# Graph network kernel: the attention loop's edge side runs one step later behind its normalisation, with a changed SyncE order

## What was changed

From the normalisation of the gathered rows on, every edge stage of ScalarE, TensorE and VectorE handles the tile that it handled one step earlier before (s - 3 becomes s - 4, and so on), and the loop has one step more. The cast, the transpose and the store of the types stay where they were. The gather ring has seven buffers instead of six and the ring of transposed types five instead of four. In SyncE's step the load of the mask of tile s - 4 moves from the front to behind the store of the type row of tile s - 3 and the store of the gathered edge rows of tile s - 2.

```diff
@@ -791,14 +791,14 @@
...
             ls, clear = phase_sems("att_")
-            RX, RM, RN, RO, RB = 6, 4, 6, 5, 6
+            RX, RM, RN, RO, RB, TR = 7, 4, 6, 5, 6, 5
             xsd = lb("xsd", [P, RX, 2, RW], F32)
...
             typeb = lb("typeb", [P, 2, P], BF16)
-            typesT = lb("typesT", [P, 4, P], BF16)
+            typesT = lb("typesT", [P, TR, P], BF16)
             mask_in_t = lb("mask_in_t", [P, RM, 2, OTHERS, P], BF16)
@@ -834,7 +834,7 @@
...
             masks_in = [ls(f"masks_in{u}") for u in range(RM)]
-            trow_out = [ls(f"trow_out{u}") for u in range(4)]
+            trow_out = [ls(f"trow_out{u}") for u in range(TR)]
             h_ready, ats_ready, types_cast, types_seen, h_seen, types_out = (
@@ -849,7 +849,7 @@
...
             y_done, x1_step, x1_done, not_done = ls("ny_done"), ls("nx1_step"), ls("nx1_done"), ls("not_done")
-            STEPS = ET + 12
+            STEPS = ET + 13
@@ -935,18 +935,11 @@
...
                             node_load(0)
-                        k = s - 4
-                        if on(k):
-                            v, n = k % RM, place_of(k)
-                            sp.wait_ge(trow_out[k % 4], k // 4 * 16 + 16)
-                            if k >= RM:
-                                sp.wait_ge(hm_ready, k - RM + 1)
-                            sp.dma_start(mask_in_t[:, v], type_row[n].rearrange("(e t) q -> e t q", e=2)[:, 1:TYPES].partition_broadcast(P)).then_inc(masks_in[v], 16)
                         k = s - 3
...
                             sp.wait_ge(types_out, k + 1)
-                            sp.dma_start(type_row[n], typesT[0:K18:SPLIT, k % 4]).then_inc(trow_out[k % 4], 16)
+                            sp.dma_start(type_row[n], typesT[0:K18:SPLIT, k % TR]).then_inc(trow_out[k % TR], 16)
                         k = s - 4
@@ -961,6 +954,13 @@
...
                             sp.dma_start(xd_rows[n * P:(n + 1) * P], xsd[:, v, 1, 0:NW]).then_inc(spilled[v], 16)
+                        k = s - 4
+                        if on(k):
+                            v, n = k % RM, place_of(k)
+                            sp.wait_ge(trow_out[k % TR], k // TR * 16 + 16)
+                            if k >= RM:
+                                sp.wait_ge(hm_ready, k - RM + 1)
+                            sp.dma_start(mask_in_t[:, v], type_row[n].rearrange("(e t) q -> e t q", e=2)[:, 1:TYPES].partition_broadcast(P)).then_inc(masks_in[v], 16)
                         if s % 2 == 0 and og(s // 2 + 1):
@@ -994,7 +994,7 @@
...
                                                      [P, 2, TYPES, SPLIT]), ACT.Copy).then_inc(types_cast, 1)
-                        k = s - 10
+                        k = s - 11
                         if on(k) and k % NB == NB - 1:
@@ -1010,7 +1010,7 @@
...
                             m.then_inc(nhb_done, 1)
-                        k = s - 3
+                        k = s - 4
                         if on(k):
@@ -1019,13 +1019,13 @@
...
                                                      scale=xsd[:, v, e, C_RSTD:C_RSTD + 1]).then_inc(h_ready, 1)
-                        k = s - 8
+                        k = s - 9
                         if on(k):
...
                             nc.scalar.activation(msg_all[:, n * P:(n + 1) * P], msgp, ACT.Copy).then_inc(msg_done, 1)
-                        k = s - 6
+                        k = s - 7
                         if on(k):
@@ -1034,7 +1034,7 @@
...
                             nc.scalar.activation(qT[:, k % 3], qp, ACT.Copy).then_inc(q_ready, 1)
-                        k = s - 4
+                        k = s - 5
                         if on(k):
@@ -1045,10 +1045,10 @@
...
                             act.wait_ge(types_seen, k + 1)
-                            if k >= 4:
-                                act.wait_ge(trow_out[k % 4], k // 4 * 16)
-                                act.wait_ge(proj_ready, k - 3)
-                            nc.scalar.activation(typesT[0:K18, k % 4], tT[0:K18], ACT.Copy).then_inc(types_out, 1)
+                            if k >= TR:
+                                act.wait_ge(trow_out[k % TR], k // TR * 16)
+                                act.wait_ge(proj_ready, k - TR + 1)
+                            nc.scalar.activation(typesT[0:K18, k % TR], tT[0:K18], ACT.Copy).then_inc(types_out, 1)
                         u = s - 4
@@ -1071,8 +1071,8 @@
...
                                 pe.wait_ge(res_done, u)
-                            if on(u - 8):
-                                pe.wait_ge(kvm_ready, u - 7)
+                            if on(u - 9):
+                                pe.wait_ge(kvm_ready, u - 8)
                             if on(u - 6):
@@ -1084,13 +1084,13 @@
...
                                 pe.wait_ge(x1_step, 2 * u)
-                            if on(s - 8):
-                                pe.wait_ge(kvm_ready, s - 7)
+                            if on(s - 9):
+                                pe.wait_ge(kvm_ready, s - 8)
                             for i in tiles_of(u):
...
                             m.then_inc(gb_ready, 1)
-                        k = s - 6
+                        k = s - 7
                         if on(k):
@@ -1105,11 +1105,11 @@
...
                                     nc.tensor.matmul(kvc[:, e], w_kv[:, t, e], hm[:, w, 0, t - 1], start=False, stop=False)
-                            nc.tensor.matmul(qp, bias9[:, 2], typesT[:, k % 4], start=False, stop=False)
+                            nc.tensor.matmul(qp, bias9[:, 2], typesT[:, k % TR], start=False, stop=False)
                             for e in range(2):
-                                m = nc.tensor.matmul(kvc[:, e], bias9[:, e], typesT[:, k % 4], start=False, stop=e == 1)
+                                m = nc.tensor.matmul(kvc[:, e], bias9[:, e], typesT[:, k % TR], start=False, stop=e == 1)
                             m.then_inc(proj_ready, 1)
-                        k = s - 4
+                        k = s - 5
                         if on(k):
@@ -1123,10 +1123,10 @@
...
                                 pe.wait_ge(types_out, k)
-                            if on(s - 5):
-                                pe.wait_ge(hs_ready, s - 4)
+                            if on(s - 6):
+                                pe.wait_ge(hs_ready, s - 5)
                             nc.tensor.matmul(tT, typeb[:, k % 2], identb[:], start=True, stop=True).then_inc(types_seen, 1)
-                        k = s - 9
+                        k = s - 10
                         if on(k):
@@ -1141,7 +1141,7 @@
...
                                 m.then_inc(att_ready, 1)
-                        k = s - 7
+                        k = s - 8
                         if on(k):
```

## What the kernel has to compute

```python
h = max(layernorm(x), 0)
x = x + hgt(h, node_type, edge_index, edge_type, ...)   # first layer: heterogeneous graph transformer
h = max(layernorm(x), 0)
return x + graph_conv_twice(h, W1, b1, W2, b2, src, dst)

# hgt: per edge, 8 heads of 16
k = type_proj(Wk, bk); q = type_proj(Wq, bq); v = type_proj(Wv, bv)   # weights chosen by the node's type
q_e, k_e, v_e = q[dst], k[src], v[src]
k_rot, msg    = k_e @ rel_att[edge_type], v_e @ rel_msg[edge_type]    # matrices chosen by the edge's type
att   = (q_e * k_rot).sum(-1) * rel_pri[edge_type] / sqrt(16)
alpha = softmax of att over the edges of one dst
aggr  = segment_sum(msg * alpha, dst)
trans = type_proj of gelu(aggr) with Wa, ba
res   = trans * a + node_inp * (1 - a)                                # a = sigmoid(skip)[node_type]
return normalised(res) * ln_g[node_type] + ln_b[node_type]
```

## Where the time went without the edit

| | us |
|---|---|
| time, median of 3 runs | 2284.49 (2282.35 to 2285.56) |
| span of the profiled execution | 2490.6 |
| VectorE busy in the span | 1737.1 (70%) |
| TensorE busy in the span | 1575.9 (63%) |
| GpSimd busy in the span | 1623.9 (65%) |
| ScalarE busy in the span | 1176.9 (47%) |

### Profiler output for the unedited kernel

How to read it: one execution, slowest core, us unless ns; L and a number is a source line. 1 busy time by engine, 2 the same in 40 slices (tenths; PEclk the granted TensorE clock), 3 DMA queues, 4 the chain that set the end, 5 groups by cost and what they waited for, 6 DMA issues and landing times. The chain is left out here.

```text
span 2490.6 us, 51072 instructions
## 1 busy us (share of the span) xinstructions
PE 1575.9 (63%) x14080; PEld 1167.3 (47%) x14080; DVE 1737.1 (70%) x5827; ACT 1176.9 (47%) x3585; POOL 1623.9 (65%) x1813
## 2 busy tenths in 40 slices
PE   5810399889999999998719999524445276751100
PEld 1200277777777777777607777323434143430000
DVE  7999588888888888888688999646778266641110
ACT  6910377777777777777525666312333222210000
POOL 0058778878878877888406677566663666667774
PEclk9955699999999999999959999755555555555555
DMA  7469676666666666666414555333333344431110
GB/s 178 110 204 327 178 164 166 160 155 166 165 165 164 166 166 161 165 166 157 111 36 135 167 172 165 90 84 106 103 105 98 73 91 88 93 78 48 42 40 26
DMA packets 422980, 325.80 MB, mean 131 GB/s; under 512 B 70832, under 2 KB 377363, under 8 KB 419733
## 3 DMA queue, kind: packets, MB, share of 16 engines
q1 hardware_dynamic: 386480, 230.75, 34.0%
q0 software_dynamic: 31360, 63.55, 13.3%
q10 hardware_dynamic: 4882, 28.42, 2.9%
HBM read 193.31 MB, written 132.49 MB: 131 GB/s over the span
## 5 line engine op out<-in xcount | busy, mean ns | idle before, releaser
L891 POOL DMA_INDIRECT att_xsd<-xt,ends_i x392 | 421.8, 1076 | 95.5 <-issue 91.7
L1217 DVE TENSOR_TENSOR att_kvm<-att_rel,att_rel_in 128x1024 f32<-128x1024 f32 x196 | 239.9, 1224 | 166.5 <-PE att_rel L1091 142.5
L1891 PE MATMUL conv_pm<-w,conv_sT 128*128 128x128 f32 x392 | 154.7, 498 | 271.0 <-issue 244.7
L1905 DVE TENSOR_TENSOR_SCAN conv_sT<-keep,conv_sT,conv_pT 128x128 f32<-128x128 bf16 x195 | 92.7, 476 | 263.9 <-DMA t<-conv_res 167.8
L1854 POOL DMA_INDIRECT conv_row<-t,idx x196 | 185.8, 948 | 131.3 <-issue 51.1
L1725 POOL DMA_INDIRECT conv_row<-ta,idx x196 | 185.5, 947 | 124.2 <-PE conv_pT L1764 56.2
L1891 PEld LDWEIGHTS conv_pm<-w,conv_sT 128*128 128x128 f32 x392 | 98.6, 312 | 346.4 <-issue 303.3
L1107 PE MATMUL att_proj<-att_hm,w_kv 128*128 128x128 f32 x1568 | 240.4, 276 | 0.0
L1859 POOL DMA_INDIRECT out_dram<-conv_res,out_i x196 | 193.5, 987 | 59.7 <-issue 59.4
L906 POOL TENSOR_TENSOR att_not<-att_nx,rb_all 128x256 f32<-128x256 f32 x196 | 169.6, 865 | 87.9 <-DVE att_nx L1256 52.1
L1107 PEld LDWEIGHTS att_proj<-att_hm,w_kv 128*128 128x128 f32 x1568 | 208.1, 193 | 0.0
(11 more groups left out here) (273 smaller groups left out, 4905.9 us busy)
## 6 DMA issues: line engine op xcount, KB each, us to landing
xt<-xr ACTq DMA_DIRECT2D x23, 1173.0 KB
att_nxr<-xt SPq DMA_DIRECT2D x97, 262.0 KB
att_mask_in_t<-type_row SPq DMA_DIRECT2D x196, 128.0 KB
ta<-att_nx SPq DMA_DIRECT2D x97, 256.0 KB
out_dram<-att_not SPq DMA_DIRECT2D x97, 256.0 KB
xr<-in_x_dram SPq DMA_DIRECT2D x20, 1088.0 KB
xd_rows<-att_xsd SPq DMA_DIRECT2D x196, 65.5 KB
edge_xr<-xd_rows SPq DMA_DIRECT2D x28, 458.5 KB
```

The lines of the kernel that those rows point to most:

```text
L891: pool.indirect_dma_start(out=xsd[:, v, k, :], out_offset=None, in_=xt, in_offset=bass.IndirectOffsetOnAxis(ap=ends_i[:, n, k:k + 1], axis ...
L1217: dve.tensor_tensor(kvm[:, w], relp, rel_in[:, v, BLOCKS[k % RT]:BLOCKS[k % RT] + 1].rearrange("p (o q) e -> p o q e", o=1).to_broadcast([ ...
L1891: nc.tensor.matmul(pm[:, k % DEEP, 0:D], sT[:, k % R], w_2[:], start=True, stop=True).then_inc(m_ready, 1)
```

## Measured

The kernel now needs 1.2% more time.

The changed kernel takes 2312.86 us (2307.88 to 2314.36, 4 runs), the kernel before on the same chip 2284.08 us. The ratio is 1.0119, with a 95% interval of 1.0094 to 1.0144: 1.2% slower, 28.8 us.

A forecast was written before the change was run, and what follows sets the result against it. The prediction took VectorE and TensorE to bound each other in the attention loop, at 4.78 us a step. Its sum was 2284.5 + 3.8 (one more step) - 3 (SyncE's stops) = 2285.3 us, range 2258 to 2304.

The forecast's parts named there:

- The steady step stays as it was, since the order inside a step does not change on ScalarE, TensorE and VectorE.: Attention loop: with work order inside a step unchanged on these three engines, the steady step stays at about 4.78 us.
- The mask multiply never waits for its load.: VectorE's multiply by the mask (L1264): its idle time is 2.7 us, put down to issue, never to a load.
- One more step costs 3.8 us.: Attention loop: the added step costs about +3.8 us, the spacing of the last steps, at most +4.8.
- SyncE's stops are worth about 3 us.: SyncE's front-of-step stop, mask load behind type row's store: 58.7 us over 55 steps, mostly hidden; removal taken as 3 us.
- The way to slower that was named: Mask load ahead in SyncE's queue; GpSimd's output-store wait grows 23.9 us and reaches VectorE: 2312 us; chance of slower 0.29.

## Afterwards

### Why the prediction was wrong

The prediction was 2285 us, no change; the kernel took 2312.86 us, 1.2% slower.

**The main cause.** GpSimd's add for the output of nodes without edges (L906) now runs at the same time as two VectorE operations that read both inputs from SBUF, the residual add (L1256) and the mask multiply (L1264). In 68 steps they take about 0.9 and 1.2 us in place of 0.39 and 0.68, and these steps are 40.4 us too long together; waits that went at the same time make up for part of that. With this add cut to 4 of 128 columns the changed kernel took 2280.9 us, 32 us less (29 us by the ratios to the kernel before); the same cut in the kernel before took 2287.6 us against 2285.6 uncut, no change. So what costs is where the add falls, not the add itself. The Trainium skill has a reason for it ("SBUF — State Buffer", section "Who interferes with whom"): a VectorE instruction with two SBUF inputs contends with a GpSimd instruction that reads SBUF, since its second input comes through an interface that both share. The trace agrees: L1264 at 702.93 us ran 1.21 us beside an add that ended at 703.59, and the multiply that reads PSUM (L1217) took 1.23 us with an add beside it (at 699.34) and 1.21 without one.

**"The steady step stays as it was, since the order inside a step does not change on ScalarE, TensorE and VectorE."** This is the step that failed. The order on each engine did stay, but GpSimd's place against VectorE's isn't fixed by it: the add started 2.3 us behind the end of the operation that feeds it (the residual add, L1256) before the change and, in most of the loop, 4.3 to 5.2 us behind it after (medians by stretches). What the steady step lacked is the term for the stretched operations: (171.1 - 136.7) + (110.6 - 78.1) = 66.9 us more on the two, against 45.6 us less of waiting ahead of the mask multiply and of L1217. The mean step went from 4.33 to 4.45 us, and the stretch from the first to the last L1217 from 843.3 to 867.7 us, 24.4 us more; the prediction had 0.

**"The mask multiply never waits for its load."** Wrong as well, and for a reason in the material: the trace that this was read from spans 2490.6 us against 2284 us timed. In a second trace of the same kernel, with a span of 2279.6 us, the mask multiply waits 26.9 us, of which 21.1 us are put down to "issue". That word means only that the profile names no releaser, so it can't show that an operation doesn't wait for a load: with SyncE's order alone changed, the mask's load came later and 132.7 of the 150.0 us of waits ahead of this multiply stood under it. The later edge side did remove the wait: 4.9 us are left, for ScalarE. How much of it is a gain of its own stays open: with the add cut in both, the changed kernel is 0.16% (4 us) below the one before, which is within the intervals.

**"One more step costs 3.8 us."** In keeping with the traces in size: the first of VectorE's multiplies L1217 comes 3.0 us later, 304.5 against 301.5 us.

**"SyncE's stops are worth about 3 us."** SyncE's wait for the type row's store did go, from 131.7 us to 7.9 us between 310 and 1100 us. But with the later edge side and the larger rings alone, the load left in its old place, SyncE still stopped 123.8 us for that store, while the mask multiply's wait was down to 4.0 us and GpSimd's wait for the output store to 2.9 us, from 14.6. No run shows a gain from the removed stop itself.

**The way to slower that was named,** GpSimd's wait for the output store doubling by 23.9 us to a time of 2312 us, has the right time by chance and the wrong mechanism. That wait was 14.6 us in the second trace of the kernel before and 4.4 us after (310 to 1100 us); it fell. Nor was its condition new: the mask's load stood ahead of the node loads and output stores before the change too.

**What moved GpSimd's add** is shown in part. With the later edge side and the larger rings alone, SyncE's order left as before, the kernel took 2298.7 us against 2282.7 for the one before, so about half of the loss (16 of 29 us, each uncertain by about 5 us) comes with the shift and the rest with the order. With SyncE's order alone it took 2384.7 us, because the mask then comes too late, so the parts do not add up. One reading fits the lags: a hold-up of GpSimd makes the add later, and it stays later until VectorE stops; before, VectorE's stops for late masks let GpSimd catch up, and after, nothing does. In the changed kernel's trace the lag went from 2.3 and 3.6 us, in turns, to 4.3 and 5.4 us near 333 us, behind a wait of 1.11 us for the output store, and stayed there for many steps. With the later edge side and the larger rings alone it stayed mostly at 2.3 and 3.6 us, without a long mask multiply, until GpSimd was held up by 1.12 us near 734 us; then every second one was long, for about 100 us. In the kernel before, a stop of 2.24 us near 418 us was followed by a lag of 1.9 us where it had been 3.0. This reading is argued from the traces; no run isolates it. Moving the add to the front of GpSimd's step removed the long forms (one was left on the mask multiply, of 0.98 us) but made the gathers late, 98.3 us of waits on ScalarE, and took 2318.9 us; a place for the add that costs nothing was not found.

### What to carry to other kernels

Before shifting pipeline stages, look at what runs beside each VectorE operation with two SBUF inputs: if a GpSimd operation of similar length that reads SBUF can drift onto it, a shift that removes waits can lose more than it gains, as here with 22 us of waits gone and 67 us of stretched operations come. A group whose mean duration grows at the same shape and count (697 to 873 ns) is the sign; waits alone do not show it. And compare a trace's span with the timed runs before building on its waits: a trace 9% longer than the times hid the very wait that the change was to remove.

### What the runs showed of the hardware

Which engine pays depends on more than the meeting. In the first trace of the kernel before, the one that spans 2490.6 us, GpSimd's add starts within 0.2 us behind the start of the mask multiply in 68 steps; there the multiply keeps its 0.68 us and the add takes 1.11 us (median). One of them:

```profile
709.59 0.68 DVE L1264 TENSOR_TENSOR att_hm<-att_hs,att_mask_in_t 128x512 f32<-128x512 f32 x1
...
709.75 1.11 POOL L906 TENSOR_TENSOR att_not<-att_nx,rb_all 128x256 f32<-128x256 f32 x1 [0.69 <-DVE att_nx L1256]
```

In the 8 steps of the same trace in which the add starts up to 0.4 us ahead of the multiply, the multiply takes 0.98 to 1.21 us and the add stays at 0.73. So in this trace the engine that comes second pays: every one of the 75 multiplies during which an add starts keeps its 0.68 us. It isn't the whole rule. With SyncE's order alone changed, 31 of 58 such multiplies are longer (up to 1.79 us), and what sets them apart was not tested.

In the changed kernel, where the add meets two VectorE operations one after the other, both engines pay. The add takes about 0.97 us there (at most 1.03) against 0.73 (median of all), and GpSimd's small operation behind it (L915, 128x4) has a median of 652 ns against 233 before:

```profile
L915 POOL TENSOR_SCALAR att_nve<-att_nmv x98: 219/652/675, 284.1 to 1147.4; 128x4 f32<-128x4 f32 x98
```

Once there, the meeting stays: while it lasts, two steps take 4.83 + 4.21 = 9.04 us, and the add's lag is the same every second step. From 540 to 660 us, 14 of 27 steps have the long L1264, every second one.
